# Moving the operand store to SyncE's queue and two VectorE steps ahead in a Strassen-Winograd expert kernel

## The diff under test

- The store of a pair's operands to `x_scratch` is issued by SyncE instead of ScalarE. For pair 0 it stands at unit 1 instead of the end of unit 2; for pairs 1 to 3 at f = 5 of their first group instead of the end of f = 2. In SyncE's program it stands ahead of the split stores of the same unit.
- The high part of HT1 is cast directly after that of HB11, ahead of the copy from `BY` to `BZ`, and its rest is subtracted directly after that of HB11, ahead of `add_u2`.
- In units 1 to 6 the rest of the next unit's weight sums (`lo_sums`) is subtracted ahead of `add_u2` instead of behind it.

```diff
--- before.py
+++ after.py
@@ -364,6 +364,10 @@
                 else:
                     sp.dma_start(w_scratch[e % 2 * NF + s, :, part], split[:, part].bitcast(F32)).then_inc(done, 16)
 
+            def store_x(g):
+                sp.wait_ge(xlo_done, NX * (g + 1))
+                sp.dma_start(x_scratch[g], xop[:, g % 2].rearrange("p o h n -> p (o h n)").bitcast(F32)).then_inc(x_stored[g % 2], 16)
+
             def load_x(g):
                 sp.wait_ge(p_done[3], (g - 1) * NF)
                 sp.wait_ge(x_stored[g % 2], 32)
@@ -400,6 +404,8 @@
                 g, f = divmod(n, NF)
                 if n + 3 < NF:
                     load_raw(n + 3)
+                if n == 1:
+                    store_x(0)
                 if n == 2:
                     for j in range(2 * (NP - 2)):
                         sp.dma_start(x_copy[j // 2, j % 2], x_dram[j + 4]).then_inc(tokens_copied, 16)
@@ -407,6 +413,8 @@
                     load_raw(k)
                 if 1 <= g < NP - 1 and f == 0:
                     load_whole(g + 1)
+                if 1 <= g < NP and f == 5:
+                    store_x(g)
                 if n < NF:
                     store_gu(n)
                 if ("hi", n - 1) in prepared:
@@ -718,10 +726,6 @@
                 nc.scalar.copy(work[:, t].rearrange("p k n -> p (k n)"),
                                down_ps[:, t].rearrange("p k n -> p (k n)")).then_inc(closed[t], 1)
 
-            def store_x(g):
-                act.wait_ge(xlo_done, NX * (g + 1))
-                act.dma_start(x_scratch[g], xop[:, g % 2].rearrange("p o h n -> p (o h n)").bitcast(F32)).then_inc(x_stored[g % 2], 16)
-
             act.dma_start(out_acc[:, 0, 0], x_dram[0]).then_inc(acc_landed[0], 16)
             act.wait_ge(zero_set, 1)
             nc.scalar.activation(silu_of_zero[:], xop[:, 1, 0, 0, 0:1].bitcast(F32), ACT.Silu)
@@ -749,6 +753,7 @@
                         hi_raws(n + 1)
                     if second:
                         round_operand(HB11, g)
+                        round_operand(HT1, g)
                     if f == 2 and g > COPIED:
                         copy_sums(1, g - 1)
                     if third:
@@ -787,7 +792,6 @@
                         hi_raws(prepared["hi", n])
                         hi_sums(prepared["hi", n])
                     if second:
-                        round_operand(HT1, g)
                         round_operand(HB21, g)
                     if third:
                         round_operand(HT3, g)
@@ -801,8 +805,6 @@
                     nc.scalar.activation(h2[:, n % 2], gu_ps[:, BY, :], ACT.Silu).then_inc(s2_done, 1)
                     if g + 1 < NP:
                         hi_tokens(g + 1, f)
-                    if g < NP and f == 2:
-                        store_x(g)
 
         @block.vector
         def _(dve):
@@ -1014,11 +1016,13 @@
                 if 0 < n < NF - 1:
                     weight_sums(n + 1)
                     lo_raws_first(n + 1)
+                    lo_sums(n + 1)
                 if ("sum", n) in prepared:
                     weight_sums(prepared["sum", n])
                 if second:
                     sum_h(HT1, g)
                     rest_operand(HB11, g)
+                    rest_operand(HT1, g)
                 if third:
                     sum_h(HT3, g)
                     sum_h(HT2, g)
@@ -1031,8 +1035,6 @@
                 add_u2(n)
                 if f == 1 and 0 < g <= COPIED:
                     scale(0, n - 2)
-                if 0 < n < NF - 1:
-                    lo_sums(n + 1)
                 if n == 0:
                     weight_sums(1)
                     lo_raws_first(1)
@@ -1053,8 +1055,6 @@
                     if m >= 0 and not seven(m):
                         rest_h(1, m)
                     multiply(0, n)
-                    if second:
-                        rest_operand(HT1, g)
                     if third:
                         rest_operand(HT3, g)
                     multiply(1, n)
```

## The program it belongs to

```python
# x: (64, 64, 256) f32; E = 8 experts, D = 256, F = 1024
g = jnp.einsum('bsd,edf->ebsf', h, Wg)
u = jnp.einsum('bsd,edf->ebsf', h, Wu)
expert_outs = jnp.einsum('ebsf,efd->ebsd', jax.nn.silu(g) * u, Wd)
expert_output = jnp.einsum('be,ebsd->bsd', gating_probs, expert_outs)
shared = jnp.einsum('bsf,fd->bsd', jax.nn.silu(h @ Sg) * (h @ Su), Sd)
x = x + (1.0 - sg) * expert_output + sg * shared
```

## Where the time went without the edit

| | |
|---|---|
| median of 3 runs | 2172.97 us (2169.58 to 2173.2) |
| profiled execution, time / span | 2173.2 us / 2171.4 us |
| PE busy | 2153.2 us (99%) |
| DVE busy | 1668.5 us (77%) |
| ACT busy | 1356.1 us (62%) |
| HBM read, written | 467.96 MB, 141.56 MB: 281 GB/s over the span |
| mean granted TensorE clock | 0.998 |

### Its profile

How to read it: one execution, slowest core, us unless ns; L and a number is a source line. 1 busy time by engine, 2 the same in 40 slices (tenths; PEclk the granted TensorE clock), 3 DMA queues, 4 the chain that set the end, 5 groups by cost and what they waited for, 6 DMA issues and landing times.

```text
span 2171.4 us, 29961 instructions
## 1 busy us (share of the span) xinstructions
PE 2153.2 (99%) x9435; PEld 1774.4 (82%) x9435; DVE 1668.5 (77%) x2739; ACT 1356.1 (62%) x2464; POOL 202.6 (9%) x284
## 2 busy tenths in 40 slices
PE   8999899999999999999999999999999999999999
PEld 6888788888888888888888888888888888888887
DVE  7877578877787778877778777777778778876667
ACT  6566456666666656666666666666666666665554
POOL 0100001010010001010010010010010010010010
PEclk9999999999999999999999999999999999999999
DMA  7788857788678967797788867886789768886542
GB/s 279 279 301 315 348 218 287 300 331 304 251 288 293 330 222 279 294 340 266 267 308 323 325 241 271 295 324 228 275 309 344 275 253 321 307 319 236 227 164 90
DMA packets 111884, 609.37 MB, mean 281 GB/s; under 512 B 11568, under 2 KB 27952, under 8 KB 98864
## 3 DMA queue, kind: packets, MB, share of 16 engines
q1 hardware_dynamic: 70688, 335.34, 39.8%
q0 software_dynamic: 40320, 256.92, 33.6%
q10 hardware_dynamic: 720, 15.20, 1.8%
HBM read 467.96 MB, written 141.56 MB: 281 GB/s over the span
## 4 chain that ended last, share of the span: by engine, by line
PE 95%; DMA 2%; DVE 1%; ACT 1%; issue 0%; SPq 0%; DVEq 0%; ACTq 0%
PE gu_ps L473 20%; PE gu_ps L475 20%; PE gu_ps L474 20%; PE down_ps L484 9%; PE down_ps L485 9%; PE down_ps L486 9%; PE down_ps L532 2%; PE down_ps L533 2%; PE down_ps L534 2%; DMA acc_scratch<-out_acc 1%; DMA stage<-w 1%; SPq L405 0%; ACT xop L649 0%; DMA w_scratch<-split 0%; ACT h L801 0%
## 5 line engine op out<-in xcount | busy, mean ns | idle before, releaser
L473 PE MATMUL gu_ps<-xop,gu_w 128*128 128x512 f32 x2016 | 787.7, 391 | 12.4 <-ACT gu_ps L744 6.9
L475 PE MATMUL gu_ps<-xop,gu_w 128*128 128x512 f32 x2016 | 785.8, 390 | 0.0
L474 PE MATMUL gu_ps<-xop,gu_w 128*128 128x512 f32 x2016 | 785.3, 390 | 0.0
L971 DVE TENSOR_TENSOR u<-p_sb,gu_ps 128x512 f32<-128x512 f32 x288 | 197.8, 687 | 393.2 <-PE gu_ps L475 391.6
L473 PEld LDWEIGHTS gu_ps<-xop,gu_w 128*128 128x128 f32 x2016 | 379.1, 188 | 98.6 <-ACT gu_ps L744 10.1
L985 DVE TENSOR_TENSOR h<-u,h 128x512 f32<-128x512 f32 x576 | 396.0, 690 | 82.2 <-ACT h L801 70.8
L475 PEld LDWEIGHTS gu_ps<-xop,gu_w 128*128 128x128 f32 x2016 | 379.0, 188 | 79.3
L474 PEld LDWEIGHTS gu_ps<-xop,gu_w 128*128 128x128 f32 x2016 | 379.2, 188 | 78.1
L801 ACT ACTIVATE h<-gu_ps 128x512 f32<-128x512 f32 x288 | 172.1, 598 | 402.2 <-PE gu_ps L475 402.2
L464 POOL DMA_DIRECT2D gu_w<-w_scratch x280 | 202.4, 723 | 1929.5 <-PE gu_ps L475 1709.7
L810 DVE TENSOR_TENSOR hop<-h,hop 128x512 fp32r<-128x512 f32 x545 | 373.8, 686 | 0.7 <-ACT hop L665 0.7
(11 more groups left out here) (63 smaller groups left out, 1598.2 us busy)
## 6 DMA issues: line engine op xcount, KB each, us to landing
gu_w<-w_scratch POOLq DMA_DIRECT2D x280, 896.0 KB, 6.4
xop<-x_scratch SPq DMA_DIRECT2D x32, 3584.0 KB, 17.9
w_scratch<-split SPq DMA_DIRECT2D x128, 576.0 KB, 4.4
acc_scratch<-out_acc SPq DMA_DIRECT2D x32, 1024.0 KB, 6.3
out_acc<-acc_scratch SPq DMA_DIRECT2D x32, 1024.0 KB
stage<-w SPq DMA_DIRECT2D x72, 384.0 KB, 3.8
dn_w<-w_scratch SPq DMA_DIRECT2D x64, 256.0 KB, 7.7
x_scratch<-xop ACTq DMA_DIRECT2D x4, 3584.0 KB, 15.2
```

The lines of the kernel that those rows point to most:

```text
L473: nc.tensor.matmul(out, gu_w[:, s, 0, c], xop[:, x, b, 0], start=first, stop=False, skip_group_check=True)
L474: nc.tensor.matmul(out, gu_w[:, s, 1, c], xop[:, x, b, 0], start=False, stop=False, skip_group_check=True)
L475: return nc.tensor.matmul(out, gu_w[:, s, 0, c], xop[:, x, b, 1], start=False, stop=True, skip_group_check=True)
L971: nc.vector.tensor_tensor(u2[:], p7_sb[:], gu_ps[:, BY, :], ALU.add).then_inc(u2_done, 1)
```

## Expected

TensorE, busy 99% of the span, was taken as the bound, so only stalls could be saved: 2173 - 3.6 - 4.6 is 2165 us, plus 1.5 us for new small stalls, gave 2166.5 us, range 2159 to 2176 us.

## On the chip

Run time went up by 0.72%.

| | before | changed |
|---|---|---|
| median | 2171.69 us (2169.58 to 2173.2, 4 runs) | 2187.49 us (2185.21 to 2188.32, 4 runs) |
| ratio | | 1.0072, 95% interval 1.0054 to 1.0089 |
| span of the profiled execution | 2171.4 us | 2183.1 us |
| PE waits on the copy from `BY` to `BZ` | 2.8 us, 1 time | 10.3 us, 21 times |

The changed kernel is slower by 0.7%, about 16 us. The two executions profiled lie 11.7 us apart.

What follows compares the result with a forecast made beforehand.

Steps and rivals of the forecast that it cites:

- The step that failed: HT1 casts and subtractions move into idle time of ScalarE and VectorE; TensorE shows no wait there, so worth 0.
- The first operand store: Issued one unit earlier, it finishes before the late raw weight load, whose stall shrinks from 4.6 to about 1 us.
- The last operand store: It no longer shares transfer engines with the split store ScalarE awaits at 236 us; that stall goes, 4.6 us less.
- The stall left as it is: ScalarE's wait at 256 us: earlier accumulator store end and 15 us of queueing about cancel, so no change.
- The new small stalls of pairs two and three: Allowance for new small stalls in the second and third pair: 1.5 us added.
- The earlier low parts of the weight sums: They free the stage some 0.6 us sooner, off the path.
- The rival named: Transfers behind 3.5 MB stores 15 us late; 256 us stall grows 8 us, two new of 4.6: 2182 us; slower 0.14.

## Looking back

### Why the prediction was wrong

**The main cause.** The slowdown comes from the HT1 cast on ScalarE, moved ahead of the copy that TensorE's fifth product needs. Moved alone in the kernel before, the cast gave 2188.6 us against 2171.4, as much as the whole change (2187.5). With the cast left early, but VectorE's sum for it made ahead of 1.3 us of split subtractions, the time was 2168.5 us. So it was the cast's wait for VectorE and not its length or its place as such. ScalarE runs its program in order: while the cast waits (1.50 us in unit 1 of group 17), the copy behind it waits too, although its own input was ready. There the copy came 1.10 us late and could bear 0.59. In 21 of 31 groups this left TensorE idle, 10.3 us in all, and put it back 16.6 us. The 21 are those in whose unit 0 weights of the next expert are split; in the ten others the cast waited 0.36 us at most and nothing was lost.

**The step that failed.** The prediction said that the HT1 casts and subtractions move into idle time of ScalarE and VectorE, and that since TensorE shows no wait there they are worth 0. That idle time was there: ScalarE was idle for 0.93 us before the copy. But it lay before the sum was there. In unit 1 of group 17 the sum ran from 1045.60 to 1046.29 us in the kernel before and the copy started at 1045.74. So a cast put ahead of the copy could start 0.55 us after the copy's time, and held it up by another 0.53 us (from the start of the cast to that of the copy in the changed kernel): 1.1 us in all. In the kernel before, product 5 started on TensorE 0.59 us after the copy's end, so the copy could bear only that much. The times of the sum, the copy and the product were all in the trace of the kernel before. That ScalarE is idle ahead of the copy isn't enough; the arrival of the cast's input should have been set against the start of the copy that it overtakes. "TensorE shows no wait" is true of the old order and tells nothing of the slack in the new one. VectorE's order is the other half: the Trainium skill, page "DVE: scalar operands, raw-bit mode, write accounting and state across instructions", section "Flops that outlive an instruction", calls VectorE's queue one in-order queue. The trace agrees: in the changed kernel the sum, whose last input was there at 1046.47 us, stood behind the two split subtractions and started at 1047.72 us.

**The first operand store.** The prediction had it finish before the late raw load and shrink that stall from 4.6 to 1 us. It was right and too careful: the store had landed 1.2 us before that load was issued, the stall was gone, 4.6 us, and with the store moved alone it went as well. The raw load took 11.9 us to land instead of 14.1, and was issued 1.2 us sooner.

**The last operand store.** The stall at 236 us was to go, for 4.6 us, since the store no longer runs beside the split store that ScalarE awaits; it went, for 4.8 us. That split store landed 16.8 us after its issue instead of 25.5 us. In both kernels it stands behind a 3.5 MB operand load of its own queue.

**The stall left as it is.** The earlier end of the accumulator store and the queueing behind the operand store were to cancel. They did not: the stall of ScalarE (at 256 us before) grew from 4.4 to 7.8 us, TensorE's idle time there from 2.7 to 6.1 us, and 4.3 us of the gain were given back. The accumulator store did land sooner, 10 us after its issue instead of 22.7, but the split store was now issued 0.46 us behind a 3.5 MB store that took 16.7 us, and landed after 19.8 us instead of 9.0 us. The Trainium skill, page "DMA: Bandwidth & Descriptors", section "Two DMAs through the same engine are not ordered", says that within one queue of one DMA engine descriptors start in order but are pipelined. The landing fits that: 0.6 MB behind 3.5 MB took 19.8 us, against a median of 4.4 us over the span; no row shows the start of a descriptor. Nor does a run separate the order in one queue from plain sharing: a weight load that GpSimd issued at the same time as the 3.5 MB store, on another queue, took 16.9 us against a median of 6.3 us.

**The new small stalls of pairs two and three**, 1.5 us in the sum, did not come: the start of the SiLU into `h2` in the changed kernel stays 4.2 to 4.3 us ahead of that before through groups 1 and 2.

**The earlier low parts of the weight sums** were put down as off the path. Nothing speaks against it: with them and the moved store the kernel took 2167.9 us (0.9984 of the time before), with the moved store alone 2168.5 us (0.9990), and the intervals overlap.

**The rival named** gave 2182 us by the shared queue: each transfer behind a 3.5 MB store 15 us late, the stall 8 us longer and two new ones. That time is nearer to the 2187 us measured, but by another way. The split store did land late, but the stall cost only 4.3 us more, no other appeared, and the kernel with the moved store but without the HT1 steps took 2167.9 us.

The sum as it should have been, from the profiled executions: -4.6 (raw load) - 4.8 (first late cast) + 4.3 (second) + 16.6 (HT1) = +11.5 us; the spans differ by 11.7 us. The medians differ by 15.8 us. The two profiled executions lie at the edge: 2173.2 us is the slowest of four before, and 2185.0 us lies below all four times of the changed kernel, together 4.0 us off the medians. What made the other executions different isn't shown; the length of the early stalls does differ between profiles, as the second late cast waited 7.4, 7.8, 7.9 and 9.8 us in four kernels with the moved store. By the medians the parts don't add up either: the HT1 steps alone cost 15.4 us and the rest of the change gains 3.5 us, which makes 11.9 us and not 15.8. That the changed kernel keeps its early gain is seen in its profile alone; the 3.9 us stay open.

### What to carry to other kernels

Before an instruction is moved ahead of another on an in-order engine, look up when its input arrives and compare that with the time at which the overtaken one starts; idle time ahead of it is of use only from that arrival on. Set the delay that comes out against the time between the end of the overtaken one and its consumer's start, here 0.59 us. Then follow the input's own engine: work that stands before the producer in its program, even work for something else, is part of the chain. If an early consumer is wanted, move its producer first; here that one moved line took 19 us off the changed kernel. Before a large store is moved, look which short transfer that somebody waits for is under way beside it or stands behind it. Here the short one took 25.5 us beside a large store of another queue (and behind a large load of its own), and 19.8 us right behind a large store of its own queue, so that neither place was free; which is better wasn't measured.

### What the runs showed of the hardware

An idle gap of TensorE costs more than the idle time shown. In the unit at 1048.80 us the gap is 0.41 us, but the starts of the two matmuls lie 0.80 us apart, where 0.23 us is usual, and the next start comes 0.34 us later; the unit lost 0.7 us. Of the difference 0.16 us comes from the way in which the profile draws a matmul: 0.39 us long, though the next starts after 0.23 us. Over the 21 groups 10.3 us of idle time went with 16.6 us lost. The granted clock doesn't account for it. Around this gap the windows of the changed kernel show 1.00 throughout:

```profile
1048.00:1050.00 2.00, 1.59 (x8) 1.00 (x7) 1.70 (x3) 1.56 (x4) 0.00 (x0) 1.00 1.07 345
1050.00:1052.00 2.00, 2.00 (x10) 1.63 (x9) 1.38 (x2) 1.47 (x3) 0.00 (x0) 1.00 0.83 295
```

After the 6.1 us gap, on the other hand, the granted clock was 0.56 in the 4 us from 251 us, near the lower level of 1.2 GHz, and matmuls started 0.43 us apart instead of 0.23.
